# The feed-forward layer moved per batch into the last two rounds of the attention loop, its weight binarised in the first two

## The diff under test

The third phase is removed. Its weight is loaded in round 0, binarised by ScalarE and VectorE at the end of round 0, transposed on TensorE in round 1, and stored to a new tensor `binary_dram`; in round 64 it is loaded into the space of the projection weights. The 16 outputs j = 4 b + o (four matmul steps each) are computed in this order: j = 0 to 3 (batch 0) in round 64, j = 4 to 7 and j = 8 between the hops of round 65, j = 9 to 15 after the loop. The sigmoids and multiplies of each batch are put among the work of ScalarE and VectorE of these rounds, in buffers of the attention that are free by then, and the result is written into `xacc` and stored from there. The part of the diff that carries it:

```diff
+        bias = sb("bias", [P, KC])
+
+
+        def halves(x):
+            return x.rearrange("p (k s) -> p k s", s=SEQ)
+
+        tok = lambda x: halves(x[:, :, :, :].rearrange("p c h e -> p (c h e)"))
+        heads_view = lambda x: x[:, :, :, :].rearrange("p h c s -> p h (c s)")
+        alpha = junk[:, 0:2 * KC].rearrange("p (i k) -> p i k", k=KC)
+        ffn_w = [x[:, :, :] for x in gate_z]
+        ffn_bw = [tok(ktok), tok(vtok)]
+        ffn_turned = [tok(oraw), heads_view(attn2[1])]
+        base = [(gb[:, :, :], mix_e[:, :, :]), (qkT2[0][:, :, :], heads_view(pair[0])),
+                (gate_z[0][:, :, :], heads_view(attn2[0])), (gb[:, :, :], mix_e[:, :, :])]
+        later = [xs[0][:, 0, :, :], xs[1][:, 0, :, :], xs[0][:, 1, :, :], xs[1][:, 1, :, :]]
...
+        LAST = ITERS - 1
+        FFN_BANK = (x2, x0, x0, x0, x0, lane[0], lane[1], x0, lane[0], lane[1], x0, lane[0], lane[1], x0, lane[0], lane[1])
 
...
+            def load_later(b):
+
+                sp.dma_start(later[b].bitcast(F32), t["later_dram"].rearrange("(k p) s -> p k s", p=P)[:, :, sl(b, SEQ)]).then_inc(later_in[b], 16)
 
...
+                if l is None and m == LAST:
+                    store_mix(KC * BATCH - 1)
+                    sp.wait_ge(S["mix_stored"], 16 * KC * BATCH)
+                    sp.wait_ge(S["z_full"], 2 * LAST)
+                    load_later(0)
+                    sp.wait_ge(S["ffn_turn_stored"], 32)
+                    sp.wait_ge(S["qk_full"], 2 * ITERS)
+                    for w, cols in ((w_high, slice(0, 256)), (w_low, slice(256, 512))):
+                        sp.dma_start(w[:, :, 0:256].bitcast(F32), t["binary_dram"][:, :, cols]).then_inc(S["ffn_turn_in"], 16)
+                    load_later(2)
...
+                    w = t["ffn_w"].rearrange("(k p) i -> p k i", p=P)
+                    for i in range(2):
+                        sp.dma_start(ffn_w[i], w[:, 2 * i:2 * i + 2, :]).then_inc(S["ffn_w_in"], 16)
+                    sp.dma_start(bias[:, :], t["ffn_b"]).then_inc(S["ffn_w_in"], 16)
...
+                if m == 0:
+                    sp.wait_ge(S["ffn_turn_ready"], KC)
+                    for i in range(2):
+                        sp.dma_start(t["binary_dram"][:, 2 * i:2 * i + 2, :], ffn_turned[i]).then_inc(S["ffn_turn_stored"], 16)
...
-            store_mix(KC * BATCH - 1)
-            sp.wait_ge(S["mix_stored"], 16 * KC * BATCH)
+            sp.wait_ge(S["z_full"], 2 * ITERS)
+            load_later(1)
+            load_later(3)
+            for j in range(KC * BATCH):
+                sp.wait_ge(S["ffn_out_ready"], j + 1)
+                sp.dma_start(t["out"][sl(j % KC, P), sl(j // KC, SEQ)], xacc[:, j % KC, sl(j // KC, SEQ)]).then_inc(S["out_stored"], 16)
+            sp.wait_ge(S["out_stored"], 16 * KC * BATCH)
 
 
...
             def value_tokens(m, n):
                 W("v_ready", 2 * m + 2)
+                if m == 0:
+                    W("ffn_turn_ready", KC)
...
+            def ffn_turns():
+
+                W("ffn_bw_ready", 1)
+                for k, bank in enumerate((lane[0], lane[1], ra, rb)):
+                    for o in range(KC):
+                        ins = nc.tensor.transpose(bank[:, sl(o, P)], ffn_bw[o // 2][:, o % 2, sl(k, P)], ident[:, :])
+                    ins.then_inc(S["ffn_turn_full"], 1)
+
+            def ffn_products(j, *ks):
+
+                b, o = j // KC, j % KC
+                for k in ks:
+                    if k == 0:
+                        if j == 0:
+                            W("ffn_turn_in", 32)
+                            W("op_ready", KC * (LAST - 2) + 1)
+                        elif j == 1:
+                            W("v_conv_done", 2 * LAST + 1)
+                        free = [i for i in range(j) if FFN_BANK[i] is FFN_BANK[j]]
+                        if free:
+                            W("ffn_out_ready", free[-1] + 1)
+                    if k % 2 == 0:
+                        W("ffn_base_ready", 2 * b + k // 2 + 1)
+                    w = (w_high, w_low)[o // 2][:, k, sl(o % 2, P)].bitcast(F32)
+                    ins = mm(FFN_BANK[j][:, :], w, base[b][k // 2][:, k % 2, :], start=(k == 0), stop=(k == KC - 1))
+                if ks[-1] == KC - 1:
+                    ins.then_inc(S["ffn_full"], 1)
+
+            HOP_FILL = {("v", 0, 0): (0, 0), ("v", 0, 2): (0, 1), ("v", 1, 0): (1, 2), ("v", 1, 1): (2, 3), ("v", 1, 2): (3, 4),
+                        ("qk", 0, 0): (4, 5), ("qk", 0, 1): (5, 6), ("qk", 0, 2): (6, 7), ("qk", 1, 0): (7, 8), ("qk", 1, 1): (8, 9),
+                        ("qk", 1, 2): (9, 11), ("z", 0, 0): (11, 16), ("z", 0, 2): (16, 20), ("z", 1, 0): (20, 20), ("z", 1, 2): (20, 20)}
+
...
+                def fill(first, last):
+                    for q in range(first, last):
+                        ffn_products(KC + q // KC, q % KC)
+
                 def proj(kind, i, *ks):
+                    if l is None and m == LAST and kind == "qk" and i == 1:
+                        ffn_products(0, *ks)
+                    if n == LAST:
+                        fill(*HOP_FILL[kind, i, ks[0]])
                     if (L if kind == "qk" else A):
...
                 hop(hop_os, 3)
+                if m == 0:
+                    ffn_turns()
...
+                    if l is None and m == LAST and k in (9, 10, 12):
+                        ffn_products({9: 1, 10: 2, 12: 3}[k], *range(KC))
...
+            for j in range(2 * KC + 1, 4 * KC):
+                ffn_products(j, *range(KC))
...
+            def ffn_abs():
+                W("ffn_w_in", 48)
+                for i in range(2):
+                    a(ffn_bw[i], ffn_w[i], ACT.Abs).then_inc(S["ffn_abs_ready"], 1)
+
+            def ffn_turned_copies():
+                for k, bank in enumerate((lane[0], lane[1], ra, rb)):
+                    W("ffn_turn_full", k + 1)
+                    a(ffn_turned[k // 2][:, k % 2, :], bank[:, :], ACT.Copy).then_inc(S["ffn_turn_ready"], 1)
+
+            def ffn_sigmoid(b, i):
+                W("op_ready", KC * (LAST - 2 + b))
+                if (b, i) == (0, 0):
+                    W("attn_ready", 2 * ITERS)
+                elif (b, i) == (0, 1):
+                    W("mix_stored", 16 * KC * BATCH)
+                elif (b, i) == (1, 0):
+                    W("kq_full", 3 * LAST)
+                elif (b, i) == (1, 1):
+                    W("u_full", 4 * LAST)
+                elif (b, i) == (2, 0):
+                    W("ht_ready", 2 * LAST)
+                elif (b, i) == (2, 1):
+                    W("os_full", 4 * LAST)
+                else:
+                    W("ffn_full", KC)
+                a(base[b][i], xacc[:, 2 * i:2 * i + 2, sl(b, SEQ)], ACT.Sigmoid).then_inc(S["ffn_sig_ready"], 1)
 
...
+                    if l == 0 and k == 16:
+                        ffn_abs()
+                    if m == 0 and k == 8:
+                        ffn_turned_copies()
+                        W("ffn_bw_ready", 1)
+                    if l is None and m == LAST and k in (1, 2):
+                        ffn_sigmoid(0, k - 1)
+                    if l is None and m == LAST and k == 13:
+                        ffn_sigmoid(1, 0)
+                        ffn_sigmoid(1, 1)
+                    if n == LAST and k in (4, 6):
+                        ffn_sigmoid(2, k // 2 - 2)
...
             LOOP(act, body)
+            ffn_sigmoid(3, 0)
+            ffn_sigmoid(3, 1)
...
+            def ffn_binarize():
+
+                for i in range(2):
+                    W("ffn_abs_ready", i + 1)
+                    v.tensor_reduce(alpha[:, 0, 2 * i:2 * i + 2], ffn_bw[i], AX.X, ALU.add)
+                dve.drain()
+                for i in range(2):
+                    v.tensor_scalar(ffn_bw[i], ffn_w[i], 0.0, 2.0, ALU.is_ge, ALU.mult)
+                v.tensor_scalar(alpha[:, 1, :], alpha[:, 0, :], 1.0 / DIM, None, ALU.mult)
+                dve.drain()
+                for k in range(KC):
+                    x = ffn_bw[k // 2][:, k % 2, :]
+                    v.tensor_scalar(x, x, -1.0, alpha[:, 1, k:k + 1], ALU.add, ALU.mult)
+                for op in (ALU.subtract, ALU.add):
+                    dve.drain()
+                    for i in range(2):
+                        ins = v.tensor_tensor(ffn_bw[i], ffn_bw[i], ffn_w[i], op)
+                ins.then_inc(S["ffn_bw_ready"], 1)
+
+            def ffn_base(b, i):
+
+                W("ffn_sig_ready", 2 * b + i + 1)
+                dve.wait_ge(later_in[b], 16)
+                v.tensor_tensor(base[b][i], base[b][i], later[b][:, 2 * i:2 * i + 2, :].bitcast(F32), ALU.mult).then_inc(S["ffn_base_ready"], 1)
+
+            def ffn_out(j):
+
+                W("ffn_full", j + 1)
+                x = xacc[:, j % KC, sl(j // KC, SEQ)]
+                v.scalar_tensor_tensor(out=x, in0=FFN_BANK[j][:, :], scalar=bias[:, j % KC:j % KC + 1], in1=x,
+                                       op0=ALU.add, op1=ALU.add).then_inc(S["ffn_out_ready"], 1)
+
...
+                if m == 1:
```

(46 more changed lines are left out.)

## The computation

```python
x = x + attention(bi_wkv(x, side, side, w1, u1, time_emb), ...)      # 16 key heads, 32 value heads, gated delta rule
x = x + ffn(bi_wkv(x, side, side, w2, u2, time_emb), weight, bias)

def bi_wkv(r, k, v, w, u, time_emb):                                  # forward and backward scans over the sequence
    ...
    base = jax.nn.sigmoid(r) * (num / jnp.maximum(den, 1e-08))
    return base * (0.8 + 0.2 * tf)

def ffn(x, weight, bias):
    alpha = jnp.mean(jnp.abs(weight), axis=1, keepdims=True)
    bw = jnp.where(weight >= 0, 1.0, -1.0) * alpha
    bw = stop_gradient(bw - weight) + weight
    return jnp.einsum('bsi,oi->bso', x, bw) + bias
```

## The kernel as it stood

| | |
|---|---|
| median of 3 runs | 3435.7 us (3433.08 to 3445.15) |
| profiled execution, time | 3442.66 us |
| profiled execution, span | 3440.2 us |
| TensorE (PE) busy | 3198.9 us, 93% |
| VectorE (DVE) busy | 2510.4 us, 73% |
| ScalarE (ACT) busy | 1980.4 us, 58% |
| GpSimd (POOL) busy | 1584.7 us, 46% |

### Its profile

One profiled execution on the slowest core, in us unless ns is written; L12 is line 12 of the kernel. 1 busy time (PEld: TensorE's weight loads), 2 busy tenths in 40 slices (PEclk: granted clock), 3 DMA queues, 4 the chain that ended last, 5 costly groups with the idle time before them and its releaser, 6 DMA issues. The chain is left out here.

```text
span 3440.2 us, 57288 instructions
## 1 busy us (share of the span) xinstructions
PE 3198.9 (93%) x18210; PEld 2536.0 (74%) x18210; DVE 2510.4 (73%) x5351; ACT 1980.4 (58%) x4826; POOL 1584.7 (46%) x2825
## 2 busy tenths in 40 slices
PE   0249999999999999999999999999999999999977
PEld 0238787787877878778877878778787788878753
DVE  7756777777777777777777777777777777777743
ACT  6725665566555665556655666555655566555631
POOL 7643545444454445444454545444454535454310
PEclk9989999999999999999999999999999999999978
DMA  3322222222222322222222222222222222232102
GB/s 112 127 60 74 83 82 59 83 84 74 70 78 82 87 78 61 83 85 71 82 65 83 87 77 75 72 82 75 77 65 83 86 77 88 59 83 80 41 7 110
DMA packets 295389, 265.67 MB, mean 77 GB/s; under 512 B 221584, under 2 KB 250384, under 8 KB 285840
## 3 DMA queue, kind: packets, MB, share of 16 engines
q1 hardware_dynamic: 286160, 131.99, 15.6%
q10 hardware_dynamic: 8928, 130.03, 10.2%
HBM read 232.30 MB, written 29.62 MB: 76 GB/s over the span
## 5 line engine op out<-in xcount | busy, mean ns | idle before, releaser
L689 PE MATMUL x<-xs,w_high 128*128 128x512 f32 x3072 | 1054.3, 424 | 24.0 <-POOL w_low L1336 13.5
L922 ACT ACTIVATE uvec<-rb,cpos 128x128 f32<-128x128 f32 x512 | 160.0, 364 | 856.6 <-PE rb L709 856.6
L689 PE MATMUL x<-xs,w_low 128*128 128x512 f32 x1536 | 609.0, 396 | 0.0
L689 PEld LDWEIGHTS x<-xs,w_high 128*128 128x128 f32 x3072 | 525.8, 191 | 87.8 <-POOL w_low L1336 14.0
L998 ACT ACTIVATE slot<-lane 128x512 fp32r<-128x512 f32 x640 | 364.5, 649 | 147.7 <-PE lane L813 147.7
L1319 POOL TENSOR_TENSOR block_step<-block_in 64x14 f32<-64x14 f32 (+6 forms) x896 | 229.6, 256 | 341.6 <-DMA block_in<-blocks_dram 220.3
L689 PEld LDWEIGHTS x<-xs,w_low 128*128 128x128 f32 x1536 | 289.8, 189 | 66.4
L1295 POOL TENSOR_TENSOR lower<-bt,offdiag 128x512 fp32r<-128x512 f32 x128 | 163.3, 1276 | 366.1 <-DVE bt L1171 361.5
L1078 DVE SCALAR_TENSOR_TENSOR cacc<-x,cwv,cacc 128x511 f32<-128x511 f32 (+2 forms) x384 | 281.7, 747 | 38.3 <-ACT cacc L909 3.5
L1078 DVE SCALAR_TENSOR_TENSOR cacc<-x,cwqk,cacc 128x511 f32<-128x511 f32 (+2 forms) x384 | 281.2, 746 | 27.1 <-ACT cacc L909 5.9
L1321 POOL TENSOR_TENSOR block_in<-block_in,block_step 64x14 f32<-64x14 f32 (+6 forms) x896 | 237.3, 265 | 131.1 <-issue 5.9
(11 more groups left out here) (230 smaller groups left out, 7458.4 us busy)
## 6 DMA issues: line engine op xcount, KB each, us to landing
xs<-mix_dram ACTq DMA_DIRECT2D x62, 2048.0 KB, 7.7
gb<-cum_dram SPq DMA_DIRECT2D x128, 256.0 KB, 4.2
w_in<-in_w_qkvz SPq DMA_DIRECT2D x48, 512.0 KB, 4.1
w_out<-in_w_out SPq DMA_DIRECT2D x16, 512.0 KB, 5.8
blocks_dram<-bt SPq DMA_DIRECT2D x512, 8.0 KB, 1.5
inverse_dram<-block_out SPq DMA_DIRECT2D x64, 128.0 KB, 2.2
inv<-inverse_dram SPq DMA_DIRECT2D x512, 16.0 KB, 1.9
xacc<-in_x SPq DMA_DIRECT2D x4, 1024.0 KB, 10.8
```

Source lines behind the costliest of these rows:

```text
L689: ins = mm(PROJ_BANK[kind][i][:, :], w, x, start=(k == 0 and j == 0), stop=(k == KC - 1 and j == 2))
L922: ins = a(uvec[:, h, :], rb[:, sl(h, HD)], ACT.Copy, scale=sm2[p]["cpos"][:, ch, h:h + 1])
```

## A guess before measuring

The prediction took the serial 82.4 us tail after the last attention output to set the end. Its terms, -55 + 12 - 2 + 4 = -41 us from the median of 3435.7, gave 3395 us, range 3381 to 3410.

## Measured

Faster: a run takes 1.3% less time than it did.

The changed kernel takes 3396.09 us (median of 4 runs, 3393.1 to 3396.61), beside 3438.25 us for the kernel before in the runs that it was compared with: ratio 0.9874, interval 0.9860 to 0.9888. TensorE is busy 3187.6 us (94%).

The account below looks back on a forecast made before the run.

Parts of the forecast that it names:

- The end: After the last attention output: the tail falls from 82.4 to about 27.5 us, minus 55 us.
- Batch 3's sigmoid and multiply: After the last attention output: batch 3's sigmoid and product should hide behind batch 2's remaining 12 steps.
- The round before the last: Round 64, nearly full on TensorE: 16 product steps (13.8 us) and side work there add 12 us.
- 3 hidden in gaps: Round 64: of the 13.8 us of its 16 steps, perhaps 3 us fall into gaps.
- the side cost of sigmoids and multiplies: Round 64: sigmoids and multiplies in the inversion chain cost about 1 us more.
- The last round: Round 65, bound by hops between engines: with 20 steps in its gaps, minus 2 us, uncertain by 6.
- a busier TensorE keeps its full clock: Round 65, at granted clock 0.64: a busier engine should keep its full clock and shorten hops and output products.
- more than these gaps hold: Round 65: its 20 steps, 17.3 us, exceed the gaps of a TensorE busy 38.06 of 52 us.
- The start: First rounds: binarisation (VectorE 10.2 us) and transposes (3.7 us) are mostly hidden, plus 4 us.

## Afterwards

### Why the prediction was right, and where its terms were off

**The outcome.** The time forecast was 3395 us, 41 below the kernel before; measured were 3396.09, 42 below. The main cause is the stretch behind the last attention output, which took 82.44 us in the profiled execution of before and takes 27.35 now. Most of the gain comes in two parts of similar size. With loads, binarisation and transposes done early but all 64 product steps still after the loop, the stretch is 58.27 us, and the kernel took 3420.75 us, beside 3443.31 for the kernel before on the same chip: 22.6 us (15 to 28 by the 95% interval of the ratio) are the preparation that no longer stands at the end, less what it costs elsewhere. With 20 of the steps then put between the hops of the last round the stretch is 41.12 us, and the kernel took 3397.6, another 23.2. The sum, 45.7, is more than 42 because the kernel before, whose single runs lie between 3431.51 and 3445.15 us, had a median of 3443.31 in these runs and of 3438.25 beside the change. The 16 steps that the change puts into the round before the last add little: 3396.09 us with them there, 3397.6 with them after the loop.

**The end: right.** The prediction took 55 us off the stretch behind the last attention output (28 steps of 0.86 us and 3.4 us of last add and store stay). It went from 82.44 to 27.35 us. Batch 3's sigmoid and multiply are indeed hidden: TensorE's steps follow each other without a gap from 3367.25 on.

**The round before the last: plus 12 forecast, plus 15.2 measured.** (The two last rounds are counted here from VectorE's first copy into `state` for one unit to that for the next.) The steps were sized well. The 13.8 us of steps were to cost 11, with 3 hidden in gaps; the round took 60.78 us with them and 48.90 to 49.83 without, so 11 to 12. The mis-sized term is the side cost of sigmoids and multiplies, "about 1": without any step this round still took 3.4 to 4.3 us more than the 45.53 of before. Counted to the round's last add into `xacc`, which leaves out the first hops of the next round, it is 4.3 to 5.2 us more than the 40.03 of before. Part of it can be read from the trace of the kernel with all steps after the loop. There TensorE, in front of the fourth chunk, waits 2.12 us for VectorE's update of `state`, where it waited 1.00 before, since the batch-0 multiply (1.21 us) runs just ahead of that update:

```profile
3285.20 1.21 DVE L1370 TENSOR_TENSOR gb<-gb,xs 128x1024 f32<-128x1024 f32 x1
3286.34 0.60 DVE L1225 SCALAR_TENSOR_TENSOR state<-state,egl,rc 128x128 f32<-128x128 f32 x2
3286.99 0.70 PE L747 MATMUL ra<-state,qkT 128*128 128x256 f32 x2 [2.12 <-DVE state L1225]
```

In the kernel before:

```profile
3284.65 0.70 PE L697 MATMUL ra<-state,qkT 128*128 128x256 f32 x2 [1.00 <-DVE state L1091]
```

After that gap the granted clock falls, to 0.58 in the next stretch, where the kernel before kept 1.00 (same windows; first the kernel with all steps after the loop, then the kernel before):

```profile
3285.00:3291.00 6.00, 2.59 (x10) 1.85 (x11) 4.88 (x11) 2.65 (x7) 0.00 (x0) 0.85 0.24 23
3291.00:3297.00 6.00, 6.00 (x21) 4.88 (x21) 2.31 (x4) 3.55 (x15) 1.64 (x1) 0.58 0.01 1
```

```profile
3285.00:3291.00 6.00, 4.58 (x26) 3.54 (x25) 2.56 (x7) 3.61 (x15) 0.43 (x1) 1.00 0.32 63
3291.00:3297.00 6.00, 6.00 (x47) 5.55 (x45) 1.89 (x2) 5.65 (x16) 1.21 (x1) 1.00 0.00 0
```

In the change itself TensorE waits in order for the two batch-0 multiplies, inside the hops, and the four steps of the first output bring 3.4 us of work there:

```profile
3286.46 2.05 PE L892 MATMUL x<-gb,w_high 128*128 128x512 f32 x2 [1.68 <-DVE gb L1376]
...
3293.27 1.98 PE L892 MATMUL x<-mix_e,w_high 128*128 128x512 f32 x4 [2.01 <-DVE mix_e L1376]
```

That these waits and the clock make up the whole side cost is argued from the traces and not shown; no run took them away one by one.

**The last round: minus 2 forecast, minus 6.7 measured.** The mechanism was right (a busier TensorE keeps its full clock, and the hops get shorter), and its size was off, by the sentence that 20 steps are "more than these gaps hold". They are held entirely. The gaps were read from a busy time of 38.06 in 52 us, and that busy time was long because the clock was low; the window also takes in the end of the round before. In the last round by itself (39.08 us) TensorE was busy 27.31 us at a mean granted clock of 0.55. In the change it is busy 31.24 of 32.40 us at 1.00, of which 17.2 are the steps: by that estimate its own work is about 14 us, and the gaps are 18.4.

The hops show it. In the kernel before, the chunks of the recurrence are 7.4 to 7.5 us apart at a granted clock of 0.50, in the change 5.0 to 5.1 us (VectorE's `state` updates, the first at 3318.68 before and 3335.05 after):

```profile
3326.05 0.61 DVE L1091 SCALAR_TENSOR_TENSOR state<-state,egl,rc 128x128 f32<-128x128 f32 x2 [3.05 <-PE rc L722]
3333.55 0.60 DVE L1091 SCALAR_TENSOR_TENSOR state<-state,egl,rc 128x128 f32<-128x128 f32 x2 [3.40 <-PE rc L722]
```

```profile
3340.07 0.61 DVE L1231 SCALAR_TENSOR_TENSOR state<-state,egl,rc 128x128 f32<-128x128 f32 x2 [1.97 <-PE rc L772]
...
3345.19 0.60 DVE L1231 SCALAR_TENSOR_TENSOR state<-state,egl,rc 128x128 f32<-128x128 f32 x2 [1.13 <-PE rc L772]
```

The clock of these hops before:

```profile
3318.00:3342.00 24.00, 15.92 (x48) 11.15 (x46) 6.95 (x23) 5.09 (x22) 0.20 (x1) 0.50 0.00 1
```

In the kernel with all steps behind the loop, whose hops kept the full clock in its profiled execution, the chunks are 5.0 and 5.1 us apart as well: the steps only fill time in which TensorE would wait for VectorE and ScalarE. Two runs show it directly. With 20 steps whose results are thrown away the kernel took 3415.02 us, without them 3420.75, though TensorE had 17.2 us more work; the last round took 32.40 us at a clock of 1.00, as in the change. With the 20 useful steps of this round moved behind the loop, and all else as in the change, the last round took 39.80 us at a clock of 0.55.

So of the 23.2 us that useful steps bring here, 17.2 are work moved into waiting time, as the end of the traces shows (58.27 to 41.12 us). The rest, about 6 us, is put down to the clock, and its size is not fixed: the kernel with the 20 steps moved behind took 3415.55 us, which leaves 2.3 beside the change, while a round in which the clock fell was 6.7 to 7.4 us longer in the traces. Without steps the clock does not fall equally early each time, and executions of kernels with the same start differ by up to 3.3 us before these rounds begin.

Of the two levels of the clock the Trainium skill says, in "TensorE: Matmul & The Clock Gate", section "What's actually happening": "the default state is throttled, and activity releases the throttle". In the last round the trace agrees: the 0.50 of the hops before is the page's lower level of 1.2 GHz out of 2.4, and the 1.00 with steps between them is the upper one. For the start of the program it does not: in the first 200 us of the kernel before the profile grants 1.00, though TensorE is busy for only 34 of them.

**The start: plus 4 forecast, plus 0.2 measured.** The prediction counted the binarisation as mostly hidden; it is hidden as far as the traces resolve. It stops TensorE for 7.68 us in round 1, but TensorE had been waiting 13.53 us later in that round for GpSimd to split the weights, and this wait is 1.81 us now. The 0.2 is from one pair of executions; at the first copy into `state`, at 287.43 us in the kernel before, the five kernels with the early binarisation lie between 2.3 us ahead and 0.7 behind.

That the time was met within 1 us is in part luck. The errors of the terms (+3.2, -4.7, -3.8, -0.1 at the end, and 0.9 in the rounds between) leave -4.4: the profiled pair gained 45.4 us of span where 41 were forecast. The medians gained only 42.2, since the profiled execution of the kernel before (3442.66 us) was 4.4 above its median and that of the change 0.5.

### What to carry to other kernels

A dependent chain of small matmuls, bound by the hand-over between engines, is the place for independent TensorE work: here its gaps took 17.2 us of steps for nothing, and the clock that they kept up made the round no longer, and mostly shorter. To see how much fits, count the gaps at full clock: a busy time taken at a low granted clock makes them look too small. A round where TensorE is already 91% busy is not such a place: of 16 steps there (13.8 us) about 2.8 were hidden, and the helpers that they need (multiplies ahead of the recurrence's own VectorE work) delayed the chain. Preparation that depends on no result belongs into a stretch where TensorE waits for another engine anyway, as it waited 13.53 us for GpSimd in round 1 here.

### What the runs showed of the hardware that was not expected

Without steps in the last round, the clock falls there early in some traces and late in another. It was 0.50 in the hops of the kernel before, and 0.55 over the round with its 20 steps behind the loop; with all 64 steps behind the loop the hops ran at 1.00 in the profiled execution, and the clock fell after them. That this differs between executions of one kernel too is likely but not shown: that profiled execution took 3416.41 us, the three others of the same kernel, which have no trace, 3420.16 to 3422.79 at lower mean clocks (0.987 to 0.989, beside 0.991). Among the kernels timed here, the runs of one with steps in that round lie within 1.9 to 3.5 us of each other, of one without them within 5.0 to 13.3 us (the kernel before, 7 runs: 3431.51 to 3444.84).

GpSimd's power operation on 128x8 values took 1.64 to 1.67 us in all 64 executions in the kernel before. In the last round of the change it took 2.55 us, while VectorE multiplied two tensors beside it:

```profile
3352.80 1.22 DVE L1376 TENSOR_TENSOR attn<-attn,xs 128x1024 f32<-128x1024 f32 x1
3352.96 2.55 POOL L1569 TENSOR_TENSOR rstd<-rarg,powers 128x8 f32<-128x8 f32 x1 [53.97 <-DVE rarg L1255]
```

In the last rounds of the four other kernels with this multiply it took 2.55 us, too. The Trainium skill, "GPSIMD Engine Reference", section "1. Specifications", says that GpSimd shares its SBUF interfaces with VectorE, with contention where a VectorE instruction has two SBUF inputs; the 0.9 us fit that, but no run here moved the multiply away.
